# Seven Strassen pairs instead of five in the second layer of a two-layer normalized 1x1 convolution

### Which function is being tuned?

```python
def _gn(v, G=32, eps=1e-5):
    B_, H_, W_, C_ = v.shape
    g = v.reshape(B_, H_, W_, G, C_ // G)
    m = jnp.mean(g, axis=(1, 2, 4), keepdims=True)
    s = jnp.var(g, axis=(1, 2, 4), keepdims=True)
    return ((g - m) / jnp.sqrt(s + eps)).reshape(v.shape)

# x: (8, 64, 128, 512) float32; W: (512, 512); b: (512,)
x = x + jnp.tanh(jnp.einsum('btsd,do->btso', _gn(x), L0_conv_W) + L0_conv_b)
x = x + jnp.tanh(jnp.einsum('btsd,do->btso', _gn(x), L1_conv_W) + L1_conv_b)
```

### Which lines change?

`SHARED` becomes the seven pairs from unit 18 to unit 31; only units 16 and 17 of layer 1 stay plain. The first pair takes product x21 ahead of t1; the last pair has its own order of products and its own combination `u4`, with a fourth bank group for x22. The ratios are made by GpSimd instead of VectorE. Unit 16's tanh and those of nearly all pairs are added by accumulating transfers; rows 2 and 3 of unit 28, rows 0 and 1 of unit 29, and units 17, 30 and 31 by VectorE. W's sums are split in another order, half of them earlier. The last output is one product of full width, with tanh, add and store in two halves behind it.

```diff
-SHARED = (19, 21, 24, 26, 28)
+SHARED = (18, 20, 22, 24, 26, 28, 30)
...
-W_SPLITS = tuple((m, j) for m in range(5) for j in range(2))
-W_SPLITS_OF_T1, W_SPLITS_OF_SUMS = 4, 8
+FIRST = SHARED[0]
+FIRST_PRODUCTS = (PRODUCTS[0], PRODUCTS[3], *PRODUCTS[1:3], *PRODUCTS[4:])
+LAST = UNITS - 2
+LAST_PRODUCTS = (*PRODUCTS[:4], ("x22", 3, 3), *PRODUCTS[4:6])
+W_SPLITS = ((0, 0), (0, 1), (1, 0), (2, 0), (3, 0), (1, 1), (2, 1), (3, 1), (4, 0), (4, 1))
+W_SPLITS_EARLY, W_SPLITS_OF_T1, W_SPLITS_OF_SUMS = 5, 6, 8
...
-BY_DMA = tuple(v for u in SHARED[:-1] for v in (u, u + 1))
+BY_VECTOR = (28,)
+BY_DMA = [(CHUNKS, o) for o in range(KT)] + [(u, o) for u in range(CHUNKS, LAST) if u in SHARED or u - 1 in SHARED for o in range(KT)
+          if not (u in BY_VECTOR and o >= 2 or u - 1 in BY_VECTOR and o < 2)]
+STORED_FIRST = sorted({u for u, o in BY_DMA})
...
+COMBINED_LAST = ("c11", "u4", "c12", "c22")
...
@@ gpsimd
+            def make_ratios():
+                pool.wait_ge(rstd_ready, LAYERS * KT)
+                pool.tensor_scalar(minus_scale[:, :], rstd[:, 1, 2:4], -1.0, None, ALU.mult).then_inc(ratios_ready, 1)
...
             invert(1, KT - 1)
 
-            pool.wait_ge(first_stored, 16 * len(BY_DMA))
+            make_ratios()
+            pool.wait_ge(first_stored, 16 * len(STORED_FIRST))
             for u, o in dma_outputs:
                 pool.wait_ge(tanh_done, output_count[u, o])
                 pool.dma_start(out[chunk_of(u), o], ring[:, o, chunk_of(u)], accum_op=ALU.add).then_inc(dma_added, 16)
@@ tensor
-            for h, half in enumerate(HALF_CHUNKS):
-                bank = half_bank(h)
...
-                for k in range(KT):
-                    s = slots[u, k]
-                    pe.matmul(bank, w_lo[l][:, k, cols], x_hi(s)[:, half], start=k == 0, stop=False)
-                    pe.matmul(bank, w_hi[l][:, k, cols], x_lo(s)[:, half], start=False, stop=False)
-                    matmul = pe.matmul(bank, w_hi[l][:, k, cols], x_hi(s)[:, half], start=False, stop=k == KT - 1)
-                matmul.then_inc(half_done, 1)
@@ scalar
+                if o == KT - 1:
+                    split_shared_w(0, W_SPLITS_EARLY)
...
+            squash_each((u, 0), (u, 1), (u + 1, 0))
+            keep_product(u, "t3", 0)
+            squash(u + 1, 1)
+            keep_product(u, "t3", 1)
+            squash_each((u + 1, 2), (u, 2), (u + 1, 3))
+            act.wait_ge(steps_done, step_count[u, ("t4", 1), 1])
             for h, half in enumerate(HALF_CHUNKS):
-                act.wait_ge(half_done, h + 1)
-                act.activation(half_bank(h), half_bank(h), ACT.Tanh,
+                act.activation(half_tanh_of(h), bank_of(u, ("t4", 1), 1)[:, half], ACT.Tanh,
                                bias=bias[:, tile(1, KT - 1):tile(1, KT - 1) + 1]).then_inc(half_tanh, 1)
@@ vector
             low(CHUNKS, 2)
+            low_shared_w(0, 2)
             low_w(1, KT - 1)
             lows((CHUNKS + 1, 2), (CHUNKS, 3), (CHUNKS + 1, 3))
-            for k in range(KT - 1):
-                low(CHUNKS + 2, k)
+            low_shared_w(2, W_SPLITS_EARLY)
...
+            n = items.index((FIRST, ("x11", 0)))
+            lows_at(n, n + 4)
+            low_shared_w(W_SPLITS_EARLY, W_SPLITS_OF_T1)
+            make_t1(FIRST)
+            low_shared_w(W_SPLITS_OF_T1, W_SPLITS_OF_SUMS)
+            make_t(FIRST, "t3")
+            lows_at(n + 4, n + 6)
+            make_t(FIRST, "t2")
+            add_each((FIRST - 1, 0), (FIRST - 1, 1))
+            low_shared_w(W_SPLITS_OF_SUMS, len(W_SPLITS))
+            low_at(n + 6)
...
+            combine(u, "u4", 0)
+            combine(u, "u4", 1)
+            add(u, 0)
+            combine(u, "c12", 0)
+            add(u, 1)
+            combine(u, "c12", 1)
+            add(u + 1, 0)
+            combine(u, "c22", 0)
+            add(u + 1, 1)
+            combine(u, "c22", 1)
+            add_each((u + 1, 2), (u, 2), (u + 1, 3))
```

More of the change, by code:

```diff
@@ L99, in plan_matmuls @@
             steps += [(v, k, o) for k in range(KT) for v in (u, u + 1) for o in range(KT)]
-        elif u == UNITS - 1:
-            steps += [(u, k, o) for o in range(KT) for k in range(KT)]
         elif u in SHARED:
-            steps += [(u, (name, j), o) for name, *_ in PRODUCTS for o in range(2) for j in range(2)]
+            steps += [(u, (name, j), o) for name, *_ in {FIRST: FIRST_PRODUCTS, LAST: LAST_PRODUCTS}.get(u, PRODUCTS) for o in range(2) for j in range(2)]
         elif u not in (CHUNKS - 1, CHUNKS + 1) and u - 1 not in SHARED:
@@ L117, in preact_conv_stack @@
     for u in SHARED:
-        at = next(n for n, output in enumerate(outputs) if output[0] > u)
-        outputs[at:at] = [(u, 0), (u, 1), (u, 2), (u + 1, 2), (u, 3), (u + 1, 3), (u + 1, 0), (u + 1, 1)]
+        at = next((n for n, output in enumerate(outputs) if output[0] > u), len(outputs))
+        outputs[at:at] = [(u, 0), (u, 1), (u + 1, 0), (u + 1, 1), (u + 1, 2), (u, 2), (u + 1, 3), (u, 3)] if u == LAST else [(u, 0), (u, 1), (u, 2), (u + 1, 2), (u, 3), (u + 1, 3), (u + 1, 0), (u + 1, 1)]
     output_count = {output: n + 1 for n, output in enumerate(outputs)}
@@ L129, in preact_conv_stack @@
         if u in SHARED:
-            first, second, third, fourth = free
-            groups[u] = (first, second, third)
+            first, second, third, fourth = (free[0], free[2], free[1], free[3]) if u == FIRST else free
+            groups[u] = (first, second, third, fourth)
             free = [fourth, third, first, second]
@@ L261, in preact_conv_stack @@
         pool_outputs = [output for output in outputs if by_pool(output[0])]
-        dve_outputs = [output for output in outputs if not by_pool(output[0]) and output[0] not in BY_DMA]
-        dma_outputs = [output for output in outputs if output[0] in BY_DMA]
+        dve_outputs = [output for output in outputs if not by_pool(output[0]) and output not in BY_DMA]
+        dma_outputs = [output for output in outputs if output in BY_DMA]
         def sum_made(u, o):
@@ L268, in sum_made @@
                 return pool_added, pool_outputs.index((u, o)) + 1
-            if u in BY_DMA:
+            if (u, o) in BY_DMA:
                 return tanh_done, output_count[u, o]
@@ L275, in resumed, with chain_of @@
             return u in KEPT_AFTER and k > KEPT_AFTER[u]
+        def chain_of(u, name):
+            return 3 if u == LAST and name == "x22" else PRODUCT[name][2]
         def segment(u, k):
-            return u, PRODUCT[k[0]][2] if u in SHARED else resumed(u, k)
+            return u, chain_of(u, k[0]) if u in SHARED else resumed(u, k)
         def half_of(u, k):
@@ L297, in opens @@
             if u in SHARED:
-                return k in (("x11", 0), ("t1", 0), ("x21", 0))
+                return k in (("x11", 0), ("t1", 0), ("x21", 0)) or (u == LAST and k == ("x22", 0))
             return k == 0 or (u in KEPT_AFTER and k == KEPT_AFTER[u] + 1)
@@ L316, in taken @@
                 return product_kept, keep_count(u, {"t2": "x11", "t3": "t2", "t4": "t3"}[name], o)
-            if name == "x22":
+            if name == "x22" and u != LAST:
                 return combined, combine_count(u, "c22", o)
@@ L356, in combine_count @@
         def combine_count(u, name, o):
-            return 2 * len(COMBINED) * pair(u) + 2 * COMBINED.index(name) + o + 1
+            return 2 * len(COMBINED) * pair(u) + 2 * (COMBINED_LAST if u == LAST else COMBINED).index(name) + o + 1
         def t_count(u, name, j):
@@ L367, in sum_of @@
         def sum_of(name, o):
-            return {"x11": held[:, 0, o], "c11": held[:, 0, o], "t2": held[:, 1, o], "c12": held[:, 1, o],
+            return {"x11": held[:, 0, o], "c11": held[:, 0, o], "t2": held[:, 1, o], "u4": held[:, 1, o],
+                    "c12": held[:, 1, o],
                     "t3": third_sum[:, o], "c22": third_sum[:, o]}[name]
@@ L434, in th_of, with half_tanh_of @@
             return bank_of(u, KT - 1, o)
-        def half_bank(h):
-            return bank_of(UNITS - 1 - h, KT - 1, KT - 1)[:, HALF_CHUNKS[h]]
+        def half_tanh_of(h):
+            return t3[:, 0, HALF_CHUNKS[h]]
         def tile(l, k):
@@ L464, in _ @@
             for u in dict.fromkeys(u for u, o in outputs):
-                if u + CHUNKS in BY_DMA:
+                if u + CHUNKS in STORED_FIRST:
                     sp.wait_ge(*sum_made(u, KT - 1))
                     sp.dma_start(out[u].rearrange("k p t -> p k t"), ring[:, :, u]).then_inc(first_stored, 16)
-            for u in range(CHUNKS, UNITS):
+            for u in range(CHUNKS, LAST):
                 c = chunk_of(u)
[L471 to L474, removed]
+                if u not in STORED_FIRST:
+                    sp.wait_ge(*sum_made(u, KT - 1))
@@ L475, in _ @@
                     sp.dma_start(out[c].rearrange("k p t -> p k t"), ring[:, :, c]).then_inc(stored, 16)
[L476 to L479, removed]
-                    for h, half in enumerate(HALF_CHUNKS):
-                        sp.wait_ge(half_added, h + 1)
```

(147 more changed lines are left out.)

39 lines of the change are left out of this document (3 added, 36 removed).

### What did one profiled run look like?

The page is one execution under the profiler, slowest core; times in us unless marked ns, Lnnn a source line. Parts: engine busy times, 40 slices in busy tenths (PEclk is TensorE's granted clock), DMA queues, the critical chain, the costliest instruction groups (busy, mean ns, idle before and its releaser), DMA issues.

```text
span 362.3 us, 4676 instructions; the slowest of 8 cores (361.3 to 362.3 us)
## 1 busy us (share of the span) xinstructions
PE 356.6 (98%) x1572; PEld 294.0 (81%) x1572; DVE 310.9 (86%) x557; ACT 236.7 (65%) x376; POOL 100.4 (28%) x91
## 2 busy tenths in 40 slices
PE   8999999999999999999999999999999999999996
PEld 6877888788888888888888888888888888888885
DVE  1699898899999999999569989999977799997852
ACT  2569948774678555346436369968896789898532
POOL 0041714000006990008785200012322232331100
PEclk9999999999999999999999999999999999999999
DMA  7999998131400333330000003337766777667494
GB/s 205 322 318 309 304 310 292 31 118 59 174 2 0 116 118 117 116 118 1 0 2 0 0 2 116 116 118 89 87 87 88 162 100 114 90 87 89 58 303 162
DMA packets 23784, 44.36 MB, mean 122 GB/s; under 512 B 2128, under 2 KB 2384, under 8 KB 23760
## 3 DMA queue, kind: packets, MB, share of 16 engines
q1 hardware_dynamic: 19152, 35.66, 29.9%
q0 software_dynamic: 4608, 8.39, 17.5%
HBM read 18.88 MB, written 25.17 MB: 122 GB/s over the span
## 4 chain that ended last, share of the span: by engine, by line
PE 80%; SPq 10%; DMA 4%; ACT 2%; DVE 1%; issue 1%; ACTq 0%
PE acc L593 27%; PE acc L594 27%; PE acc L595 27%; SPq L449 10%; DMA ring<-x 4%; ACT unused_terms L626 2%; SPq L455 1%; ACT late_sums L689 0%; DVE input_stats L876 0%; PE acc L609 0%; PE acc L608 0%; PE acc L607 0%; DVE x_parts L1025 0%; ACT x_parts L647 0%; ACT acc L867 0%
## 5 line engine op out<-in xcount | busy, mean ns | idle before, releaser
L593 PE MATMUL acc<-x_parts,w_lo 128*128 128x512 f32 x388 | 151.3, 390 | 1.3 <-DVE w_lo L944 1.3
L595 PE MATMUL acc<-x_parts,w_hi 128*128 128x512 f32 x388 | 151.0, 389 | 0.0
L594 PE MATMUL acc<-x_parts,w_hi 128*128 128x512 f32 x388 | 151.0, 389 | 0.0
L593 PEld LDWEIGHTS acc<-x_parts,w_lo 128*128 128x128 f32 x388 | 72.8, 188 | 18.2 <-DVE x_parts L1025 2.1
L647 ACT ACTIVATE x_parts<-ring,moments 128x512 fp32r<-128x512 f32 x79 | 54.3, 718 | 50.5 <-PE acc L595 32.2
L595 PEld LDWEIGHTS acc<-x_parts,w_hi 128*128 128x128 f32 x388 | 72.8, 188 | 15.2
L594 PEld LDWEIGHTS acc<-x_parts,w_hi 128*128 128x128 f32 x388 | 72.8, 188 | 14.8
L1025 DVE SCALAR_TENSOR_TENSOR x_parts<-ring,moments,x_parts 128x512 fp32r<-128x512 f32 x88 | 74.8, 879 | 8.3 <-ACT x_parts L647 6.7
L557 POOL DMA_DIRECT2D out<-ring x32 | 28.4, 1120 | 100.2 <-ACT ring L710 53.6
L884 DVE BATCH_NORM_STATS2 sum_stats<-ring 128x6 f32<-128x512 f32 x64 | 40.5, 676 | 4.0 <-POOL ring L499 4.0
L710 ACT ACTIVATE acc<-acc,bias 128x512 f32<-128x512 f32 x49 | 31.4, 659 | 14.0 <-PE acc L595 13.7
(11 more groups left out here) (97 smaller groups left out, 422.8 us busy)
## 6 DMA issues: line engine op xcount, KB each, us to landing
ring<-x SPq DMA_DIRECT2D x64, 256.0 KB, 12.0
out<-ring SPq DMA_DIRECT2D x15, 1024.0 KB, 4.6
out<-ring POOLq DMA_DIRECT2D x32, 256.0 KB, 5.2
w_raw<-w SPq DMA_DIRECT2D x8, 256.0 KB, 10.8
out<-ring SPq DMA_DIRECT2D x3, 256.0 KB, 2.1
out<-ring SPq DMA_DIRECT2D x2, 128.0 KB, 1.7
bias<-b SPq DMA_DIRECT2D x1, 4.0 KB, 11.5
```

The costliest lines, as they stand in the source:

```text
L593: pe.matmul(bank, w_of(u, k, o, 1), x_hi(s), start=opens(u, k), stop=False, skip_group_check=resumes(u, k))
L594: pe.matmul(bank, w_of(u, k, o, 0), x_lo(s), start=False, stop=False, skip_group_check=resumes(u, k))
L595: pe.matmul(bank, w_of(u, k, o, 0), x_hi(s), start=False, stop=closes(u, k), skip_group_check=resumes(u, k)).then_inc(steps_done, 1)
```

### How fast was the old version?

| | before |
|---|---|
| time, median of 3 runs | 366.03 us (365.99 to 393.21) |
| the profiled execution's own time | 364.11 us |
| its span, slowest core | 362.3 us |
| PE (TensorE matmul) busy | 356.6 us, 98%, 1572 instructions |
| DVE (VectorE) busy | 310.9 us, 86%, 557 instructions |
| ACT (ScalarE) busy | 236.7 us, 65%, 376 instructions |
| POOL (GpSimd) busy | 100.4 us, 28%, 91 instructions |
| granted TensorE clock | 0.999 to 1.0 on every core |
| accumulating transfers (L557) | 32 of 256 KB, 5.2 us to landing |

### What did the forecast say?

The prediction took TensorE to set the time: 366.0 us before, less 5.4 for 8 steps removed, plus 0.5 for the later end, gave 361.1 us, range 360.0 to 363.6, leaning upward for possible waits.

### Faster or slower?

The kernel now needs 3.4% more time.

The changed kernel is slower: 379.74 us median (377.36 to 398.3) against 366.03 us, a ratio of 1.0343 with a 95% interval of 1.031 to 1.0375. In some executions, of either kernel, the cores of one die show a lower granted clock and take longer; the ratios here leave those executions out, while medians and spreads contain them.

A forecast was written before the change was run, and what follows sets the result against it.

The forecast's parts named there:

- TensorE sets the time, and two more pairs take away 8 steps of 0.68 us, 5.4 us: In the pairs, TensorE is always busy; 28 steps a pair against 32 for two plain units save 5.4 us.
- the last output's two halves, both behind the last product now, cost 0.5 us at the end: At the end, both halves wait for product t4; the second follows one half-wide operation later, 0.42 us, put as 0.5.
- VectorE needs 17.8 us of a pair's 19.0 and keeps up: Per pair, VectorE's 28 operations take 9.3 + 8.5 = 17.8 us against TensorE's 19.0, leaving 1.2 us.
- the first pair gets its operands in time, with x21 ahead of t1 and the ratios off VectorE: At the first pair, VectorE loses ratios and unit 16's adds; x21 ahead gives 2.7 us more, so t1 is in time.
- The added accumulating transfers only need GpSimd and the queues, which have room.: Off TensorE's path, the extra accumulating transfers were taken to fit on GpSimd and the queues; no cost was added.
- the strongest way to slower: Transfers stretch 14 VectorE operations a pair, 20.0 us a pair; with unit 18 late, about 370 us; slower by over 2% 0.03.

### Why was the prediction wrong?

The prediction was 361.1 us within 360.0 to 363.6, 0.94 for a change within 2%; measured were 379.74 us, a ratio of 1.0343.

The main cause: GpSimd's accumulating transfers, 48 in place of 32, could not go out as fast as the seven pairs without a plain unit between them produced them, and the kernel ended with that queue. GpSimd issued at most three in a row and went on only when all three had landed: a batch issued from 282.54 us on had landed by 291.3 us, and the next began at 291.65. That made 3.2 us for each transfer on the slowest core and 25.6 us for the eight of a pair, against 19.0 us that TensorE needs for a pair. TensorE's last matmul began at 354.79 us, GpSimd's last batch of transfers at 368.84 us and the span ended at 377.2 us. With every third transfer left out the kernel took 362.72 us; with all 48 and twice the room for GpSimd's descriptors, which let up to six be in flight, its ratio to the kernel before was 0.9888, about 362 us; with all 48 as plain stores, without the addition, it took 362.86 us.

How the 14 us split between this pace and the closing stores of SyncE, which ran beside the last batches and stretched them (on one core from 8.0 to 12.2 us), stays open: no run moved the stores alone. With the queue relieved, the kernel with the same stores was faster than the one before.

Point by point:

- Predicted: TensorE sets the time, and two more pairs take away 8 steps of 0.68 us, 5.4 us. The gain is there; its size is less sure. Over the eight cores TensorE's last matmul began at 354.3 to 356.0 us, before at 357.9 to 359.0, about 3.8 us earlier. But the profiled execution of the kernel before took 364.11 us and its median is 366.03, so up to about 2 us of the gain may be missing from this comparison. Part of the rest is lost in the first 60 us, which the change does not touch: on the mean of eight cores TensorE had done 240.0 matmuls there against 245.0, and 856 against 862 by 200 us, 1.4 us at 0.227 us for a matmul. The four other runs of changed kernels show the same, 239 to 241. Each is one execution, and why was not tried.
- Predicted: the last output's two halves, both behind the last product now, cost 0.5 us at the end. This term was too small. From the end of the last matmul to the end of VectorE's last addition were 0.9 us before and 1.7 after: 0.7 more. And the closing stores behind it took longer: from TensorE's end to the end of the span were 3.1 us before (mean of eight cores), and 4.7 to 5.1 in the three experiments with the queue relieved. The end cost 1.6 to 1.9 us.
- Predicted: VectorE needs 17.8 us of a pair's 19.0 and keeps up. Right: 27.92 of 30 us busy, 93%, and TensorE 30.00 of 30, though VectorE had nothing left at the end (10.00 of 10 us from 340 on).
- Predicted: the first pair gets its operands in time, with x21 ahead of t1 and the ratios off VectorE. It did: no wait of TensorE for an operand of a pair shows beyond 0.4 us; from 200 to 350 us it did 660.6 matmuls against 662.9, 0.5 us.
- Predicted: "The added accumulating transfers only need GpSimd and the queues, which have room." This is the step that failed. It was said without a sum. The DMA share of 0.70 and GpSimd's 8.78 of 30 us do leave room, but neither is what limits a queue that runs empty after every third transfer. The kernel before already showed it: its page names 5.2 us to landing, and its timeline has GpSimd idle some 5 us between batches of three, mostly with "issue" as the reason. 8 transfers at those 3.0 us (21 from 253.16 to 316.52 us) are 24 us a pair, more than TensorE's 19.0. Before, the plain unit 23 let the queue catch up (the last transfer of the two pairs ahead of it was issued 20.7 us after its tanh, the second of the pair behind it 0.4 us after), and the last pair and units, which add by VectorE, let it empty; its last issue was at 336 us, ahead of the end. The change took out those pauses and added 16 transfers. Four before the first pair (unit 16's) cost nothing, they were out by 228 us, 8 us before the first pair's first tanh; the other 44 at the 3.0 us of the kernel before fill 132 us from 236 on, to 368 us. That estimate, from numbers of the kernel before alone, already lies well past TensorE's end; measured were 3.2 us each, to 377 us.
- Given as the strongest way to slower: transfers beside VectorE stretch its splits to 897 ns, 370 us. Slower did come true, but not so: the pairs' splits took 745 ns, against 738 before.

The four outputs that VectorE added in place of the queue, in an experiment, were worth 10.8 us, after which most cores ended with the closing stores, still slowed by the transfers beside them (6.6 us to landing). With the queue relieved in any of three ways (a third of the transfers left out, more room for descriptors, plain stores) the ratio to the kernel before was 0.989, 362 us: a gain of 4 us where the prediction had summed 4.9, and the end that cost over 1 us more than its 0.5 is enough to make the difference.

### What carries over to other kernels?

A transfer queue that runs behind the compute engines is a server with a pace of its own: count what a stage hands it and multiply by the time between issues in the trace, not by the busy share of the DMA engines. Where an issuing engine stands idle after a fixed number of transfers, though its data is ready and the profile names nobody who released it, look whether the queue is full: compare the landing of the last transfer with the next issue. Moving work there is free only while its demand per stage stays under that pace, and pauses that a change removes (here the plain units) were part of the balance. A cheap fix may be more room in the queue rather than fewer transfers: 1 KB more a partition for descriptors gave back the whole loss.

### What did the runs show of the hardware?

- An accumulating transfer of 256 KB from SBUF to HBM, issued by GpSimd, took 144 packets, 2.0 us of the 16 DMA engines and 6.0 us to landing; a plain store of the same bytes 80 packets, 0.7 us and 2.4 us. Its issue held GpSimd 0.87 us against 0.54.
- With 1024 bytes a partition for descriptors at most three accumulating transfers went out in a row, with 2048 up to six. GpSimd did not go on when one of them had landed but when all had: the next issue came 0.2 to 0.5 us after the last landing, in every run and on every core. With 1024 bytes this wait stood after every third and every seventh transfer, with 2048 after every seventh.
- In a batch of three from an empty queue the transfers landed 4.1, 6.8 and 7.6 us after their issues; the three issues began 0.54 us apart.
- The closing plain stores of SyncE landed in 6.0 us (256 KB) while accumulating transfers were under way, and in 2.4 to 3.1 us in the three experiments where none were left; in the kernel before, where none were left either, 2.1 us.
